# Attention inside a one-core program: the row maxima turned and sent in two halves of heads

**Profiler page.** The page is one execution under the profiler, slowest core; times in us unless marked ns, Lnnn a source line. Parts: engine busy times, 40 slices in busy tenths (PEclk is TensorE's granted clock), DMA queues, the critical chain, the costliest instruction groups (busy, mean ns, idle before and its releaser), DMA issues. The chain is left out here.

```text
span 1046.1 us, 14991 instructions
## 1 busy us (share of the span) xinstructions
PE 827.5 (79%) x4628; PEld 560.2 (54%) x4629; DVE 567.3 (54%) x1480; ACT 345.8 (33%) x725; POOL 295.7 (28%) x340
## 2 busy tenths in 40 slices
PE   6999149759699899798997998998626899999930
PEld 5887125545356466455564565554425676666620
DVE  1454617546367375483773754712269455555557
ACT  3222011035345255453552544545100333333300
POOL 1213400012012021120120211212106677777720
PEclk9999565758879798897997989778855899999975
DMA  4110064280820904607209046000050233333359
GB/s 135 41 40 20 1 76 45 36 89 1 94 31 21 122 2 73 72 21 97 28 27 118 1 74 72 21 3 21 1 180 0 81 101 100 100 100 100 99 184 339
DMA packets 48228, 72.36 MB, mean 69 GB/s; under 512 B 7728, under 2 KB 28720, under 8 KB 47920
## 3 DMA queue, kind: packets, MB, share of 16 engines
q1 hardware_dynamic: 36912, 48.61, 27.3%
q0 software_dynamic: 6912, 18.88, 5.8%
q10 hardware_dynamic: 4352, 4.20, 1.1%
HBM read 28.15 MB, written 17.83 MB: 44 GB/s over the span
## 5 line engine op out<-in xcount | busy, mean ns | idle before, releaser
L529 ACT ACTIVATE prob<-sc 128x512 f32<-128x512 f32 x320 | 183.9, 599 | 265.0 <-PE sc L863 260.1
L637 DVE CUSTOM_DVE_ANT_0 mx<-mx,causal_row 128x384 f32<-128x384 f32 (+1 forms) x256 | 155.7, 641 | 184.6 <-PE mx L840 184.3
L493 POOL TENSOR_SCALAR_AFFINE_SELECT prob<-prob 128x512 f32<-128x512 f32 x128 | 79.8, 638 | 458.9 <-ACT prob L529 458.9
L863 PE MATMUL sc<-qst,kst 50*128 50x384 f32 (+3 forms) x512 | 158.6, 403 | 60.8 <-DMA qst<-nm 44.0
L840 PE MATMUL mx<-kst,qst 48*128 48x256 f32 (+3 forms) x512 | 170.6, 423 | 20.8 <-DMA kst<-kh 13.7
L863 PEld LDWEIGHTS sc<-qst,kst 50*128 50x128 f32 x512 | 83.5, 209 | 123.0 <-DMA qst<-nm 45.7
L840 PEld LDWEIGHTS mx<-kst,qst 48*128 48x128 f32 x512 | 91.3, 213 | 37.7 <-DVE rmax L637 15.6
L875 PE MATMUL pv<-prob,val 128*32 128x512 f32 (+3 forms) x1024 | 100.1, 543 | 0.0
L1141 POOL DMA_INDIRECT xg<-xf_dram,idx x72 | 72.5, 1008 | 25.1 <-issue 21.1
L1379 PE MATMUL hp<-w,xgT 128*128 x288 | 79.6, 399 | 0.0
L1146 POOL DMA_INDIRECT y_dram<-y,goal x72 | 71.3, 990 | 29.4 <-issue 15.8
(11 more groups left out here) (187 smaller groups left out, 1338.4 us busy)
## 6 DMA issues: line engine op xcount, KB each, us to landing
qst<-qh SPq DMA_DIRECT2D x64, 128.0 KB, 6.2
kst<-kh SPq DMA_DIRECT2D x64, 128.0 KB, 8.0
at_rank<-y_dram SPq DMA_DIRECT2D x32, 256.0 KB, 8.6
xs<-xT_dram SPq DMA_DIRECT2D x8, 512.0 KB, 3.7
qst<-ql SPq DMA_DIRECT2D x32, 128.0 KB, 7.0
kst<-kl SPq DMA_DIRECT2D x32, 128.0 KB, 8.0
xf_dram<-yT SPq DMA_DIRECT2D x8, 512.0 KB, 2.9
w<-w_dram SPq DMA_DIRECT2D x2, 2048.0 KB, 10.2
```

Of the source, the lines that this page charges most:

```text
L493: pool.affine_select(out=blk, in_=blk, compare_op=ALU.is_ge, fill=0.0, base=0, pattern=[[0, GH], [1, P]], channel_multiplier=-1).then_inc( ...
L529: act.activation(dst, src, ACT.Exp, scale=HD ** -0.5).then_inc(exp_sb, 1)
L637: dve.tensor_tensor_reduce(mx[u % 3][:, 0:w], mx[u % 3][:, 0:w], causal_row[:, S - w:S], 1.0, NEG, ALU.add, ALU.max, rmax[:, i, v:v + 1]). ...
L863: mm = pe.matmul(bank[:, at:at + S - t * P], stacked(kst[p], v, SROWS, t * P, (t + 1) * P), stacked(qst[p], v, SROWS, t * P, S), start=Tru ...
```

**Starting point.**

- median of the runs: 1053.0 us
- profiled execution: time, span: 1048.02 us, 1046.1 us
- TensorE busy over the span: 827.5 us (79%)
- VectorE busy over the span: 567.3 us (54%)
- ScalarE busy over the span: 345.8 us (33%)
- TensorE, DMA and clock, 300 to 400 us: busy 91.90 of 100 us, DMA share 0.31, granted clock 0.87

**Reference program.**

```python
q = split_heads(in_features @ Wq.T)      # 16 heads of 16
k = split_heads(in_features @ Wk.T)
v = split_heads(in_features @ Wv.T)
scores = jnp.einsum('bhsd,bhtd->bhst', q, k) * scale
scores = jnp.where(causal[None, None], scores, -jnp.inf)
attn = jax.nn.softmax(scores, axis=-1)
out = jnp.einsum('bhst,bhtd->bhsd', attn, v)
```

**Modification.** The heads are parted in two halves. The maxima of the first half all come before those of the second, over all 40 slots. The rows of the first half are turned and sent within the step, three pieces behind their last maximum; those of the second half early in the next step, three pieces into the maxima of the next batch. The transposes take a place in the rotation of the three `mx` banks and in its counters. The scores wait for the rows of a half ahead of that half's first slot (0 and 20). Each half has its own semaphore and its own rows of `nm`. The stack copies go by buffer: the six of the queries as soon as the queries are split, then the six of the keys. The reductions and maxima matmuls are the same, under new indices.

```diff
...
-        rmax = sb("rmax", [P, ST, H])
-        nm = sb("nm", [32 + H, S], F32R)
-        nmh, nml = nm[0:H], nm[32:32 + H]
+        HH = H // 2
+        rmax = sb("rmax", [P, ST, 2, HH])
+        nm = sb("nm", [P - 32 + HH, S], F32R)
+        nmh, nml = ([nm[64 * half + 32 * r:64 * half + 32 * r + HH] for half in range(2)] for r in range(2))
...
-        MAX_TO = 37
+        MAX_TO = 40
         NMAX = 2 * DC * (4 + 4 + 2 + 1)
...
         def max_order():
 
-            left = [[(i, c * HC + half * HC // 2 + j, m, half) for half in range(2)
-                     for i, m in ((3, 1), (2, 1), (1, 2), (0, 4)) for j in range(0, HC // 2, m)] for c in range(DC)]
+            left = [[[(i, c * HC + half * HC // 2 + j, m, half)
+                      for i, m in ((3, 1), (2, 1), (1, 2), (0, 4)) for j in range(0, HC // 2, m)] for c in range(DC)]
+                    for half in range(2)]
             order = []
             for k in range(MAX_TO):
                 c = 1 - k % 2
                 for _ in range(first_max(k + 1) - first_max(k)):
-                    order.append(left[c if left[c] else 1 - c].pop(0))
+                    now = left[len(order) // (NMAX // 2)]
+                    order.append(now[c if now[c] else 1 - c].pop(0))
                     c = 1 - c
             return order
 
         max_units = max_order()
-        first_of_half = [min(u for u in range(NMAX) if max_units[u][3] == half) for half in range(2)]
+        TURN_BEHIND = 3
+
+        def mx_of_slot(b, k):
+
+            n = b + 1
+            items = []
+            if 0 <= n < B:
+                for u in range(first_max(k), first_max(k + 1)):
+                    items.append((n, u))
+                    if u == TURN_BEHIND - 1 and n > 0:
+                        items.append((n - 1, "turn1"))
+                    if u == NMAX // 2 + TURN_BEHIND - 1:
+                        items.append((n, "turn0"))
+            elif n == B and k == TURN_BEHIND:
+                items.append((n - 1, "turn1"))
+            return items
+
+        mx_order = [item for b in range(-1, B) for k in range(NSC) for item in mx_of_slot(b, k)]
+        mx_at = {item: at for at, item in enumerate(mx_order)}
+
+        def all_maxima(n, half):
+
+            return mx_at[n, NMAX // 2 * (half + 1) - 1] + 1
+
+        def column_of(v):
+
+            c, i = divmod(v, HC)
+            half, j = divmod(i, HC // 2)
+            return half, c * (HC // 2) + j
 
         def heads_of(v):
             return v[:, :, 0:H * VSTEP].rearrange("p i (h e) -> p i h e", e=VSTEP)
...
 
             def stack(m, half, i):
 
-                sp.wait_ge(lo_sb, 2 * DC * (m + 1))
                 n = HC // 2
-                for c in range(DC):
-                    for buf, parts in ((qst, (qh, qh, ql)), (kst, (kh, kl, kh))):
+                for w, buf, parts in ((0, qst, (qh, qh, ql)), (1, kst, (kh, kl, kh))):
+                    sp.wait_ge(lo_sb, 2 * DC * m + DC * (w + 1))
+                    for c in range(DC):
                         for r, part in enumerate(parts):
                             at = 64 * c + r * QPART
                             sp.dma_start(buf[i][at:at + QPART, half * n:(half + 1) * n].bitcast(F32),
                                          part[half * P // 2:(half + 1) * P // 2, c, :].bitcast(F32)).then_inc(stack_in[half], 16)
 
+            def max_rows(n, half, i):
+
+                sp.wait_ge(max_sb, mx_at[n, f"turn{half}"] + 1)
+                m = HC // 2
+                for c in range(DC):
+                    for r, part in enumerate((nmh, nml)):
+                        at = 64 * c + KROWS + r
+                        sp.dma_start(qst[i][at:at + 1, half * m:(half + 1) * m].bitcast(F32),
+                                     part[half][c * m:(c + 1) * m, :].bitcast(F32)).then_inc(max_in[half], 16)
+
             def step(b, p, finishes, attends, values, makes):
                 n, m = b + 1, b + 2
                 if values:
-                    stand(sp, sc_done, NSC * b, keep["passed"])
+                    after(sp, sc_done, NSC * b)
                     stack(n, 1, 1 - p)
+                if attends:
+                    max_rows(b, 1, p)
+                if values:
+                    max_rows(n, 0, 1 - p)
...
                 if makes:
                     if attends:
-                        stand(sp, sc_done, NSC * b + NSC // 2, keep["passed"])
+                        sp.wait_ge(sc_done, NSC * b + NSC // 2)
                     stack(m, 0, p)
-                if values:
-                    sp.wait_ge(nml_sb, n + 1)
-                    sp.wait_ge(nmh_sb, n + 1)
-                    for c in range(DC):
-                        for r, part in enumerate((nmh, nml)):
-                            at = 64 * c + KROWS + r
-                            sp.dma_start(qst[1 - p][at:at + 1].bitcast(F32),
-                                         part[c * HC:(c + 1) * HC, :].bitcast(F32)).then_inc(max_in, 16)
...
+            def maxima(n, u):
+                i, v, m, _ = max_units[u]
+                w = (i + 1) * P
+                at = mx_at[n, u]
+                half, col = column_of(v)
+                dve.wait_ge(max_done, at + 1)
...
+            def rows_of(n, half):
+                at = mx_at[n, f"turn{half}"]
+                rows = mx[at % 3][0:HH, :]
+                dve.wait_ge(max_done, at + 1)
+                after(dve, max_in[half], 16 * 2 * DC * n)
+                dve.tensor_scalar(nmh[half], rows, -1.0, None, ALU.mult).then_inc(nmh_sb, 1)
+                dve.wait_ge(nmh_sb, 2 * n + half + 1)
+                dve.scalar_tensor_tensor(nml[half], rows, -1.0, nmh[half].bitcast(F32), ALU.mult,
+                                         ALU.subtract).then_inc(max_sb, 1)
...
                 for k in range(NSC):
-                    if values:
-                        maxima(n, range(first_max(k), first_max(k + 1)))
+                    for n_of, what in mx_of_slot(b, k):
+                        if what == "turn0":
+                            rows_of(n_of, 0)
+                        elif what == "turn1":
+                            rows_of(n_of, 1)
+                        else:
+                            maxima(n_of, what)
...
-                    if k == after_unit["maxima"] and values:
-
-                        dve.wait_ge(maxT_done, n + 1)
-                        after(dve, max_in, 16 * 2 * DC * n)
-                        dve.tensor_scalar(nmh, mx[0][0:H, :], -1.0, None, ALU.mult).then_inc(nmh_sb, 1)
-                        dve.wait_ge(nmh_sb, n + 1)
-                        dve.scalar_tensor_tensor(nml, mx[0][0:H, :], -1.0, nmh.bitcast(F32), ALU.mult,
-                                                 ALU.subtract).then_inc(nml_sb, 1)
...
-            def max_T(n):
-                pe.wait_ge(max_sb, NMAX * (n + 1))
+            def maxima(n, p, u):
+
+                i, v, m, half = max_units[u]
+                w = (i + 1) * P
+                at = mx_at[n, u]
+                bank = mx[at % 3]
+                if u == half * NMAX // 2:
+                    pe.wait_ge(stack_in[half], 16 * STACK * (n + 1))
+                after(pe, max_sb, at - 2)
...
+                mm.then_inc(max_done, 1)
+
+            def max_T(n, half):
+                at = mx_at[n, f"turn{half}"]
+                pe.wait_ge(max_sb, max(at - 2, all_maxima(n, half)))
                 for i in range(ST):
-                    mm = pe.transpose(mx[0][0:H, i * P:(i + 1) * P], rmax[:, i, :], ident[:])
-                mm.then_inc(maxT_done, 1)
+                    mm = pe.transpose(mx[at % 3][0:HH, i * P:(i + 1) * P], rmax[:, i, half, :], ident[:])
+                mm.then_inc(max_done, 1)
...
                     values_of(n, 1, finishes)
                 for k in range(NSC):
                     if attends:
-                        if k == 0:
-                            pe.wait_ge(max_in, 16 * 2 * DC * (b + 1))
+                        if k % (NSC // 2) == 0:
+                            pe.wait_ge(max_in[k // (NSC // 2)], 16 * 2 * DC * (b + 1))
                         scores(b, p, k)
-                    if values:
-                        maxima(n, 1 - p, range(first_max(k), first_max(k + 1)))
+                    for n_of, what in mx_of_slot(b, k):
+                        if what == "turn0":
+                            max_T(n_of, 0)
+                        elif what == "turn1":
+                            max_T(n_of, 1)
+                        else:
+                            maxima(n_of, 1 - p, what)
...
-                    if k == after_unit["maxima"] and values:
-                        max_T(n)
```

More of the change, by code:

```diff
@@ L359, in attention_program @@
         tok_done, xhT_done, qk_done, v_done = (sem(n) for n in ("tok_done", "xhT_done", "qk_done", "v_done"))
-        max_done, maxT_done, sc_done, pv_done = (sem(n) for n in ("max_done", "maxT_done", "sc_done", "pv_done"))
+        max_done, sc_done, pv_done = (sem(n) for n in ("max_done", "sc_done", "pv_done"))
```

(44 more changed lines are left out.)

**Estimate beforehand.** TensorE was taken to set the pace in the attention steps, stopped mostly by waits for rows. Savings 44 + 6, less 6 added work and 6 added waits, gave 38 us: 1015 us, 1002 to 1034 in 8 of 10 cases.

**Outcome.** The edit saved 5.2% of the run time.

The kernel now takes 998.17 us (median of 4 runs, 989.96 to 1003.34) against 1051.7 us for the kernel before (now over four runs): a ratio of 0.9484, with a 95% interval of 0.9413 to 0.9554. That is 53.5 us less. The profiled execution has a span of 996.7 us, 49.4 us less than before.

The account below looks back on a forecast made before the run.

Parts of the forecast that it names:

- The average of 4.7 us: At step starts other than the longest (11.4 us): TensorE's wait for rows of maxima in each of the other seven.
- The wait for rows: At the eight attention step starts, first scores matmul waits for rows of maxima; nearly all of 44.0 us to go.
- What takes it away: First half's rows made around slot 23, landing some 25 us before use; second half's near slot 3, wanted at slot 20.
- the start-up wait: Before the first scores: 13.7 us wait loses about 6.4 us, the six key copies now behind the queries'.
- the strongest way to the other side: Turns stall maxima banks and queue, so step starts wait for late key copies; about 1060 us; slower given 0.04.
- the late transpose: At the step's end: transpose of all sixteen heads stands behind the step's last maximum, making rows late; no separate size.
- the queue: Before each step start: four row transfers stand in one queue behind twelve stack copies, taking about 13 us.
- Added waits for VectorE and for the three banks of maxima, 6 us: In attention steps: turns holding one of three maxima banks longer, and VectorE waits that now show, cost 6 us.
- Added work on TensorE, 6 us: Four more transposes a step, up to 1.02 us each at the low clock: about 6 us over the kernel.

**Why the direction was right and the size was not.**

The main cause of the gain is the order of the stack copies, the DMA copies that put queries and keys into `qst` and `kst`. The kernel before with nothing but the copies sorted by buffer, those of the queries sent as soon as the queries are split and ahead of the keys', took 998.7 us, against 998.2 us for the whole change; the kernel before took 1050.6 and 1051.7 us beside them. Twelve copies of 128 KB were issued in one run near the end of each step, and the rows of maxima, for which the next scores wait, had to pass behind them. With six of them issued earlier, rows made just as late are on time. The trace of the kernel before already pointed there. At the start of the last attention step, where no copies for a further batch stood ahead of the rows, TensorE waited 0.30 us, and the rows were in use 1.6 us behind the end of their last issue:

```profile
690.67 0.63 SPq L464 DMA_DIRECT2D qst<-nm  x1
...
692.93 0.50 PE L863 MATMUL sc<-qst,kst 50*128 50x512 f32 x1 [0.30 <-DMA qst<-nm]
```

At the six starts between the first and this one the wait was 9.7, then 3.5 to 5.6 us. The average of 4.7 us that I worked with hid this.

The Trainium skill, in "DMA: Bandwidth & Descriptors", section "Queues, rings and completion order", says that on each DMA engine the descriptors are consumed in ring order. The traces agree: from the end of the last row's issue to its use passed 6.3 us behind twelve copies, at most 2.3 us with six of them issued earlier, and 1.6 us in the last step with none ahead.

- The wait for rows goes: right. I expected nearly all of 44.0 us to go, and TensorE's list of waits has none left.
- What takes it away: wrong. I credited the two halves of heads, with the first half's rows made some 16 of the step's 40 slots sooner, and gave the order of the copies only the start-up wait and, without a price, key copies that land before the next maxima. With the rows in halves but the copies in their old order the kernel took 1037.3 us: the same twelve copies then kept the next maxima waiting, 36.0 us for key copies with the start-up (13.7) in it. Key copies that come late to the step starts are, in part, what I had named as the strongest way to the other side; with the copies sorted, 0.9 us of such a wait is left beside the start-up. With the first half's rows late again and the copies sorted, it took 994.2 us. I had named both reasons, the late transpose and the queue, and not asked which ends last. Beside the sorted copies alone, the halves bring the first scores 3.0 us sooner (205.1 against 208.1 us) and make the stretch of the exponentials 4.0 us longer (485.2 against 481.2), so they add nothing that can be measured.
- The start-up wait: the mechanism was right, the size too large. It went from 13.7 to 10.3 us, 3.4 us where I had 6.4.
- Added waits for VectorE and for the three banks of maxima, 6 us: too small. The two that grew most rose by 7.4 us, and TensorE's idle time between the first and the last exponential, apart from the wait for rows, by 11.3 us (28.7 to 40.0).
- Added work on TensorE, 6 us: this is the step that put the time outside the range. TensorE's busy time didn't rise by 6 us but fell by 13.5, from 827.5 to 814.0 us, a swing of 19.5 us. The added transposes are there (11.8 us for all transposes of the maxima, 7.8 before), but the sum had no term for the clock, and so put at nothing what the removed waits give back a second time. Behind the waits of the kernel before the granted clock stood at half: 0.51 from 357.5 to 361.0 us behind a wait that ended at 356.5, and 0.50 for 4.9 to 6.4 us behind the next three. So these waits were paid once idle and, in part, again in slow matmuls. After the change the stretches at the step starts run at 1.00 (392.0 to 397.0 us, 456.0 to 461.0 us). Filling the waits of the kernel before with useless matmuls, without sending the rows sooner, gave back 13.0 us (1037.6 against 1050.6 us; 7.7 to 20.1 by the interval), and that shows that the clock's part hangs on the idle time, not on the new order of the work.

At their measured sizes the terms of the sum are 44.0 us for the rows, 3.4 for the start-up, less 11.3 of other waits, and 13.5 of busy time: 49.6 us, against the 38 that I forecast and the 49.4 between the profiled spans. The medians lie 53.5 us apart; the spread of the runs, 13.4 us after and 5.5 before, covers the rest.

The measured parts of the span close as well: 13.8 us from an earlier first score, and 36.7 us between the first and the last exponential, of which TensorE's idle time is 21.3 us (61.3 to 40.0) and its busy time 15.5 us (460.6 to 445.2); 1.2 us come back behind it.

The Trainium skill, in "TensorE: Matmul & The Clock Gate", Part 1, says that "the default state is throttled, and activity releases the throttle". The traces agree: 0.50 behind the idle wait that ends at 424.3 us, 1.00 at the same step start with the wait filled with matmuls.

**What to carry to other kernels.**

When an engine waits for a small transfer, look first at what was issued ahead of it on its queue; issuing the large ones as their own data become ready may be all that is needed, and making the small one sooner may hand a part of the wait to the next reader of the large ones. Before crediting one of several reasons for a late arrival, look for a place in the trace where one of them is absent, such as the last turn of a pipeline. And price a wait of TensorE by more than its length: read the granted clock of the stretch behind it, and count what it runs below full clock as part of the same wait.

**What the runs showed of the hardware that was not expected.**

The granted clock fell late: in the idle stretch itself it still stood at 1.00 (353.0 to 356.5 us in the kernel before) and was at half only when TensorE was busy again (0.51 from 357.5 to 361.0 us). In a longer wait of the same kernel it had begun to fall (mean 0.82 from 419.1 to 424.3 us), and most of the half clock still lay behind it (0.50 from 424.3 to 429.2 us). So a view of the clock during the wait doesn't show what the wait costs. With the rows in halves and the copies in their old order the same was seen behind another wait, for key copies: 1.00 in the 2.8 us of waiting, and 0.50 in the 6.8 us behind it.
